# A post-norm transformer layer on eight cores: deferred Hadamard step, four weight buffers, bn_stats in the norms

## The chip, the cores and the metric

The kernel runs on the eight cores of one Trainium2 chip. Every core runs the same program on its own 1024 of the 8192 token rows; the cores exchange nothing. The metric is the device time of the slowest core in microseconds (us). Cores 0 to 3 lie on one die, cores 4 to 7 on the other. The granted clock that the profile gives for TensorE (PE) is a share of full speed: 1.00 is 2.4 GHz, 0.50 is 1.2 GHz.

## The reference, cut to what matters

```python
def _layernorm(x, axis=-1, eps=1e-5):
    m = jnp.mean(x, axis=axis, keepdims=True)
    v = jnp.var(x, axis=axis, keepdims=True)
    return (x - m) / jnp.sqrt(v + eps)
...
# B, T, D = 2, 4096, 2048; 16 heads of 128 share one key and one value head; H = 8192
# attention: causal without the diagonal, softmax, output projection with Wo and bo
x = _layernorm(x + attn(x), axis=-1)
up_gate = jnp.einsum('bsd,hd->bsh', x, W1)
up_lin = jnp.einsum('bsd,hd->bsh', x, W3)
hidden = jax.nn.silu(up_gate) * up_lin
hidden = fwht(hidden)          # Walsh-Hadamard transform over the 8192 hidden units
out = jnp.einsum('bsh,dh->bsd', hidden, W2)
x = _layernorm(x + out, axis=-1)
```

## The kernel before, in words

All five engines get an instruction list that Python code writes in program order; each engine runs its list strictly in that order, and a list entry can wait for counters of other engines. There is no scheduler, so what stands first in the code stands first in the queue. `em.op("t", ...)` adds to TensorE, `"v"` to VectorE (DVE), `"s"` to ScalarE (ACT), `"g"` and `"y"` to the DMA queues of GpSimd (POOL) and SyncE (SP). All matmuls go through the helper `MM` at line 177, so the profile shows every matmul as L177. `GA` is one large on-chip array that holds nearly all tiles; `pb` are the eight PSUM banks of 128x512.

The work per core, in order of time:

- **Projections and attention** (to about 1437 us). Between them the kernel transforms W2 by a 64-point Hadamard matrix and writes it to the DRAM tensor `W2P` (`p0_step`, lines 206 to 243). The change leaves this alone.
- **Output projection** (lines 474 to 500), which adds its result to the input rows in `R`, eight row blocks of 128x2048.
- **First layer norm** (lines 513 to 579), one row block `k` after another. DVE takes a sum over 2048 columns (L517), four squares of 512 columns with four sums (L522, L525) and seven one-column operations (to L542). ACT takes Ln and Exp (L544, L547) for the reciprocal root, DVE two more one-column operations, ACT normalizes the block (L554), casts it (L561), and TensorE transposes it in 16 pieces that ACT copies out (L573).
- **Gate and up matmuls** (lines 594 to 646), the FFN stage below. 64 passes `tau`, each over 128 hidden units. A pass has 32 matmuls with W1 into two gate banks and 32 with W3 into two up banks; even passes use banks 0 to 3, odd ones 4 to 7. For each half `th` of the 1024 rows ACT then takes silu of the gate bank (L626), DVE multiplies by the up bank into `hbuf` (L629), TensorE multiplies by the 128-point Hadamard matrix `H128` back into the gate bank (the profile names these matmuls `pb<-GA,CB`), and ACT writes the scaled result into `hid` (L640). All this stands in the list before the matmuls of the next pass.
- **Down projection** (lines 661 to 703). Two groups `tg` of four row blocks, two halves `dh` of the output columns: four sweeps, each over 64 slices of `W2P`. A slice is 256 KB, is loaded by SP (L666) into one of two buffers `w2pb`, and feeds eight matmuls, one for each PSUM bank. The load of a slice waits until the slice two before it has been used. At a sweep's end SP loads four pieces of the spilled norm output (L689, `X1S`), and DVE adds them to the banks (L694).
- **Second layer norm** (lines 704 to 760) after each group: the same arithmetic as the first (L711 to L748), normalization on ACT (L751), and the store of the output block on SP (L757). SP's list holds the stores of group 0 ahead of the slice loads of group 1.

Of the kernel before, what the change touches and what calls it, by code (L numbers as in the profile page):

```python
# [78 lines left out]
def build_program():  # L79
# [26 lines left out]
    with contextlib.ExitStack() as stack:  # L106
# [9 lines left out]
        LNS = ent(nc.sbuf_tensor("LNS", [128, 16], F32))  # L116
# [49 lines left out]
        lnsq = vf(O_LNSQ, 512)  # L166
        lnsq2 = vf(O_LNSQ2, 512)
# [344 lines left out]
        lnsq_rd = None  # L512
        for k in range(J):
            st = LNS[:, (k % 2) * 8:(k % 2) * 8 + 8]
            Rk = R[:, k * 2048:k * 2048 + 2048]
            w0 = _mx(oproj_done[k], ln_done[k - 2] if k >= 2 else None)
            a1 = em.op("v", lambda e, Rk=Rk, st=st: e.reduce_sum(st[:, 0:1], Rk, axis=AX.X),  # L517
                       waits=_mx(w0))
            sq_toks = []
            prev = lnsq_rd  # L520
            for cc in range(4):
                aq = em.op("v", lambda e, Rk=Rk, cc=cc: e.tensor_mul(  # L522
                    lnsq, Rk[:, cc * 512:cc * 512 + 512], Rk[:, cc * 512:cc * 512 + 512]),
                    waits=_mx(w0, prev))
                ar = em.op("v", lambda e, st=st, cc=cc: e.reduce_sum(  # L525
                    st[:, 1 + cc:2 + cc], lnsq, axis=AX.X), waits=_mx(aq))
                prev = ar
                sq_toks.append(ar)
            lnsq_rd = prev
            a3 = em.op("v", lambda e, st=st: e.tensor_add(st[:, 1:2], st[:, 1:2], st[:, 2:3]),  # L530
                       waits=_mx(*sq_toks))
            a4 = em.op("v", lambda e, st=st: e.tensor_add(st[:, 3:4], st[:, 3:4], st[:, 4:5]),
                       waits=_mx(*sq_toks))
            a5 = em.op("v", lambda e, st=st: e.tensor_add(st[:, 1:2], st[:, 1:2], st[:, 3:4]),
                       waits=_mx(a3, a4))
            a6 = em.op("v", lambda e, st=st: e.tensor_scalar_mul(st[:, 0:1], st[:, 0:1], 1.0 / D),
                       waits=_mx(a1))
            a7 = em.op("v", lambda e, st=st: e.tensor_scalar_mul(st[:, 1:2], st[:, 1:2], 1.0 / D),
                       waits=_mx(a5))
            a8 = em.op("v", lambda e, st=st: e.tensor_mul(st[:, 2:3], st[:, 0:1], st[:, 0:1]),  # L540
                       waits=_mx(a6))
            a9 = em.op("v", lambda e, st=st: e.tensor_sub(st[:, 1:2], st[:, 1:2], st[:, 2:3]),  # L542
                       waits=_mx(a7, a8))
            b1_ = em.op("s", lambda e, st=st: e.activation(st[:, 3:4], st[:, 1:2], AF.Ln,  # L544
                                                           bias=EPSB[:, 1:2]),
                        waits=_mx(a9, tEPS))
            b2_ = em.op("s", lambda e, st=st: e.activation(st[:, 4:5], st[:, 3:4], AF.Exp,  # L547
                                                           scale=-0.5),
                        waits=_mx(b1_))
            b3_ = em.op("v", lambda e, st=st: e.tensor_mul(st[:, 5:6], st[:, 0:1], st[:, 4:5]),  # L550
                        waits=_mx(b2_, a6))
# [42 lines left out]
        hid_w0 = _mx(tSpill, tAT, p0_done)  # L594
        for tau in range(64):
# [6 lines left out]
            mmg = mml = None  # L602
            for c in range(DC):
                for th in range(2):
                    pg = pb[base + th]
                    mmg = em.op("t", lambda e, pg=pg, sl=sl, c=c, th=th: MM(
                        e, pg[:], w1b[sl][:, c * 128:c * 128 + 128],
                        x1T[:, c * 1024 + th * 512:c * 1024 + th * 512 + 512],
                        c == 0, c == DC - 1),
                        waits=_mx(tl1, tX1T, ffn_ps_rd[base + th]) if c == 0 else (),  # L610
                        inc=(c == DC - 1 and th == 1))
            for c in range(DC):
                for th in range(2):
# [6 lines left out]
                        inc=(c == DC - 1 and th == 1))  # L620
            w1_rd[sl] = mmg
            w3_rd[sl] = mml
            tvms = []
            for th in range(2):
# [3 lines left out]
                    waits=_mx(mmg, silu_rd[sl] if th == 0 else None))  # L628
# [3 lines left out]
                    waits=_mx(ts_, mml, hbuf_rd[sl] if th == 0 else None))  # L632
                tvms.append(tvm)
                ffn_ps_rd[base + 2 + th] = tvm
                mh = em.op("t", lambda e, pg=pg, sl=sl, th=th: MM(
                    e, pg[:], H128, hbuf[sl][:, th * 512:th * 512 + 512], True, True),
                    waits=_mx(tvm, ts_))
                if th == 1:
                    hbuf_rd[sl] = mh
                ev = em.op("s", lambda e, pg=pg, tau=tau, th=th: e.activation(  # L640
                    hid[:, tau * 1024 + th * 512:tau * 1024 + th * 512 + 512],
                    pg[:], AF.Identity, scale=FW),
                    waits=_mx(mh, hid_w0 if tau == 0 else None))
                ffn_ps_rd[base + th] = ev
                hid_wr.append(ev)
            silu_rd[sl] = _mx(*tvms)
        tHID = _mx(*hid_wr)

        w2pb = [vb(O_C + i * 2048, 1024) for i in range(2)]
        x1rl = [vf(O_C + 4096 + i * 4096, 1024) for i in range(2)]  # L650
        outst = [vf(O_C + 12288 + i * 8192, 2048) for i in range(2)]
        w2_rd = [_mx(w1_rd[0], w3_rd[0], silu_rd[0], hbuf_rd[0]),
                 _mx(w1_rd[1], w3_rd[1], silu_rd[1], hbuf_rd[1])]
# [6 lines left out]
        lnsq2_rd = None  # L660
        for tg in range(2):
            for dh in range(2):
                mm_last = [None] * 4
                for tau in range(64):
                    sl = tau % 2
# [3 lines left out]
                                  p0_done if (tg == 0 and dh == 0 and tau < 2) else None))  # L669
# [34 lines left out]
            for tt in range(4):  # L704
                k = tg * 4 + tt
                sg = S1g[:, tt * 2048:tt * 2048 + 2048]
                st = LNS[:, (tt % 2) * 8:(tt % 2) * 8 + 8]
# [25 lines left out]
                a7 = em.op("v", lambda e, st=st: e.tensor_scalar_mul(st[:, 1:2], st[:, 1:2],
                                                                     1.0 / D),
                           waits=_mx(a5))
                a8 = em.op("v", lambda e, st=st: e.tensor_mul(st[:, 2:3], st[:, 0:1], st[:, 0:1]),
                           waits=_mx(a6))
                a9 = em.op("v", lambda e, st=st: e.tensor_sub(st[:, 1:2], st[:, 1:2], st[:, 2:3]),  # L738
                           waits=_mx(a7, a8))
# [154 lines left out]
```

How the kernel before makes its waits and increments, by code:

```python
            def run(eng):  # L769
                lastw = {}
                def wait_tok(sc, val):
                    if sc in "gy":
                        n = val // 16
                        l = (n - 1) % NL
                        lv = 16 * ((n - 1) // NL + 1)
                        key = (sc, l)
                        if lastw.get(key, -1) < lv:
                            eng.wait_ge(lanes[sc][l], lv)
                            lastw[key] = lv
                    else:
                        if lastw.get(sc, -1) < val:
                            eng.wait_ge(sems[sc], val)
                            lastw[sc] = val
                for fn, ws, tok in em.ops[eng_char]:
                    if ANALYZE is not None:
                        ANALYZE(eng_char, fn, ws, tok)
                    for (sc, val) in ws:
                        wait_tok(sc, val)
                    if tok is not None and tok[0] in "gy":
                        n = tok[1] // 16
                        if n > NL:
                            wait_tok(tok[0], 16 * (n - NL))
                    ins = fn(eng)
                    if tok is not None:
                        if tok[0] in "gy":
                            n = tok[1] // 16
                            ins.then_inc(lanes[tok[0]][(n - 1) % NL], 16)
                        else:
                            ins.then_inc(sems[tok[0]], 1)
```

## Time and profile before

| what | value |
|---|---|
| median of 3 runs | 3850.34 us (3843.12 to 3856.62) |
| profiled execution, its own time | 3857.93 us |
| its span on the slowest core (core 0) | 3856.3 us |
| spans of the eight cores | 3823.5 to 3856.3 us |
| mean granted clock, cores 0 to 3 / 4 to 7 (medians) | 0.818 / 0.833 |
| PE busy | 2794.3 us, 72% of the span |
| chain that ended last: PE / DMA / DVE / ACT | 60% / 18% / 8% / 8% |

The chain that ended last follows the work back from the last instruction and says what each step waited for. 60% of it is matmuls; the DMA share is mostly loads of `W2P` slices (8% of the span) and stores of `W2P` (7%). Busy time alone doesn't say what a stage costs, since the stages have different limits, so the rows further down go by stage.

### The profile page before, as it was taken

Reading aid. Unit: us, or ns where it says so; the run is one execution under the profiler, and the core shown is the slowest. Engines: PE = TensorE matmul, PEld = TensorE weight load, DVE = VectorE, ACT = ScalarE, POOL = GpSimd, SP = SyncE. Lnnn points to the kernel's source line nnn. Section 1 sums busy time; section 2 is a strip of 40 time slices with the busy share of each in tenths; the row PEclk is TensorE's granted clock in tenths of the full one; section 3 lists DMA queues with packets and bytes.
Section 4 is the critical chain, followed back from the end, with each engine's and each line's share of the span. In section 5 each row is a group of like instructions: output and inputs, shape, how many; then the busy total and the mean of one; then the engine's idle time right before and its main releaser. Section 6 shows DMA issues by size and latency. Waiting matters only on the chain.

```text
span 3856.3 us, 29251 instructions; the slowest of 8 cores (3823.5 to 3856.3 us)
## 1 busy us (share of the span) xinstructions
PE 2794.3 (72%) x9884; PEld 988.6 (26%) x10080; DVE 727.4 (19%) x1064; ACT 767.9 (20%) x1387; POOL 150.6 (4%) x280
## 2 busy tenths in 40 slices
PE   4788567777787777845888888888888776727672
PEld 1223111111121212212333333333333322202220
DVE  0111454432323222253000000000000000040004
ACT  1112233444444441134111111111111000010001
POOL 1000000000000000000000000000000000000000
PEclk8678566777788888876888888888888999969896
DMA  6432411111100112322111111111111133323332
GB/s 187 136 109 68 130 49 39 38 28 33 33 22 27 28 41 90 116 77 88 54 51 55 50 54 55 55 55 54 51 55 50 54 112 112 109 93 109 104 108 94
DMA packets 96470, 276.78 MB, mean 72 GB/s; under 512 B 11716, under 2 KB 11844, under 8 KB 91976
## 3 DMA queue, kind: packets, MB, share of 16 engines
q0 software_dynamic: 34512, 139.48, 12.3%
q1 hardware_dynamic: 61816, 135.43, 11.1%
q8 instruction: 86, 1.41, 0.2%
q14 instruction: 56, 0.46, 0.0%
HBM read 224.54 MB, written 50.33 MB: 71 GB/s over the span
## 4 chain that ended last, share of the span: by engine, by line
PE 60%; DMA 18%; DVE 8%; ACT 8%; issue 6%; DVEq 0%; SPq 0%; ACTq 0%; POOL 0%; POOLq 0%
PE pb L177 60%; DMA GA<-W2P 8%; DMA W2P<-GA 7%; DVE GA L629 2%; ACT GA L228 2%; DMA GA<-X1S 2%; DVE GA L232 2%; ACT GA L409 2%; DVE pb L406 1%; ACT GA L640 1%; ACT GA L626 1%; DMA GA<-XBT 1%; DVE LNS L719 1%; DVE GA L716 1%; DVE LNS L711 0%
## 5 line engine op out<-in xcount | busy, mean ns | idle before, releaser
L177 PE MATMUL pb<-GA 128*128 128x512 bf16 x8382 | 2285.4, 415 | 371.9 <-DMA GA<-W2P 210.2
L177 PEld LDWEIGHTS pb<-GA 128*128 128x128 bf16 x8576 | 856.4, 103 | 1734.9 <-issue 1085.0
L177 PE MATMUL pb<-GA,CB 64*64 64x512 bf16 (+2 forms) x1214 | 522.2, 447 | 534.0 <-DVE GA L232 227.3
L409 ACT ACTIVATE GA<-pb 128x512 bf16<-128x512 f32 x576 | 340.9, 597 | 544.6 <-PE pb L177 423.0
L177 PEld LDWEIGHTS pb<-GA,CB 128*1 128x1 bf16 (+2 forms) x1216 | 109.3, 95 | 927.0 <-issue 925.8
L629 DVE TENSOR_TENSOR GA<-GA,pb 128x512 bf16<-128x512 f32 x128 | 88.1, 688 | 1191.7 <-PE pb L177 1068.8
L232 DVE CAST GA<-pb 64x512 bf16<-64x512 f32 x256 | 164.5, 678 | 378.6 <-DMA W2P<-GA 198.9
L640 ACT ACTIVATE GA<-pb 128x512 bf16<-128x512 f32 x128 | 76.4, 597 | 594.6 <-PE pb L177 594.6
L228 ACT CAST GA<-pb 64x512 bf16<-64x512 f32 x256 | 136.8, 578 | 265.3 <-PE pb L177 193.8
L626 ACT ACTIVATE GA<-pb 128x512 f32<-128x512 f32 x128 | 76.0, 594 | 515.6 <-PE pb L177 515.6
L406 DVE TENSOR_TENSOR pb<-pb,GA 128x512 f32<-128x512 f32 x128 | 89.0, 698 | 423.8 <-PE pb L177 419.8
L694 DVE TENSOR_TENSOR GA<-pb,GA 128x512 f32<-128x512 f32 x32 | 20.6, 686 | 683.0 <-DMA GA<-X1S 683.0
L214 POOL DMA_DIRECT2D GA<-W2T x128 | 66.3, 518 | 1530.5 <-PE pb L177 1520.3
L425 DVE RECIPROCAL RR<-RR 1x512 f32<-1x512 f32 x32 | 106.9, 3341 | 3.7 <-DVE RR L421 0.5
L177 PE MATMUL pb<-CB,GA 128*128 128x128 bf16 x160 | 33.3, 259 | 86.9 <-ACT GA L561 56.7
L740 ACT ACTIVATE LNS<-LNS,EPSB 128x1 f32<-128x1 f32 x8 | 2.4, 294 | 412.7 <-DVE LNS L738 412.7
L740 ACT ACT_TABLE_LOAD x1 | 1.3, 1283 | 351.7 <-DVE LNS L738 351.7
L598 POOL DMA_DIRECT2D GA<-W1S x64 | 34.0, 532 | 879.0 <-PE pb L177 762.1
L493 DVE TENSOR_TENSOR GA<-pb,GA 128x512 f32<-128x512 f32 x32 | 22.1, 692 | 178.7 <-PE pb L177 178.7
L340 ACT ACTIVATE GA<-pb,BQ 128x512 bf16<-128x512 f32 x32 | 20.3, 684 | 156.2 <-PE pb L177 156.2
L600 POOL DMA_DIRECT2D GA<-W3S x64 | 34.0, 531 | 398.0 <-PE pb L177 388.9
L451 DVE TENSOR_TENSOR GA<-pb,GA 128x512 bf16<-128x512 f32 x32 | 22.1, 692 | 116.2 <-ACT GA L447 116.2
(59 smaller groups left out, 435.1 us busy)
## 6 DMA issues: line engine op xcount, KB each, us to landing
GA<-W2P SPq DMA_DIRECT2D x256, 256.0 KB, 2.6
GA<-W2T POOLq DMA_DIRECT2D x128, 256.0 KB, 3.8
W2P<-GA SPq DMA_DIRECT2D x128, 256.0 KB, 4.0
GA<-W1S POOLq DMA_DIRECT2D x64, 512.0 KB, 3.8
GA<-W3S POOLq DMA_DIRECT2D x64, 512.0 KB, 3.8
GA<-XBT POOLq DMA_DIRECT2D x8, 2048.0 KB, 12.9
GA<-WQS POOLq DMA_DIRECT2D x4, 2048.0 KB, 9.3
GA<-XOWN SPq DMA_DIRECT2D x1, 8192.0 KB, 31.2
```

Of the source, the lines that this page charges most:

```text
L177: return e.matmul(out, lhsT, rhs, start=start, stop=stop, skip_group_check=True)
L214: tl = em.op("g", lambda e, wi=wi, src=src: e.dma_start(wi[0:64, :], src), waits=_mx(p0_state["wi_rd"][sl], tCB))
L228: te = em.op("s", lambda e, ps=ps, q4=q4: e.copy(p0_st[0:64, q4 * 512:q4 * 512 + 512], ps[0:64, :]), waits=_mx(tm, p0_state["st_rd"]))
L232: te = em.op("v", lambda e, ps=ps, q4=q4: e.tensor_copy(p0_st[0:64, q4 * 512:q4 * 512 + 512], ps[0:64, :]), waits=_mx(tm, p0_state["st_rd"]))
L406: dep = em.op("v", lambda e, qp=qp, q4=q4: e.tensor_add(qp[:], qp[:], maskP[:, q4 * 512:q4 * 512 + 512]), waits=_mx(mm, tMask))
L409: texp = em.op("s", lambda e, qp=qp, slot=slot: e.activation(pbuf[slot], qp[:], AF.Exp, scale=SC), waits=_mx(dep, pbuf_rd[slot]))
L425: r2 = em.op("v", lambda e: e.reciprocal(RR[0:1, 512:1024], RR[0:1, 0:512]), waits=_mx(r1))
L626: ts_ = em.op("s", lambda e, pg=pg, sl=sl, th=th: e.activation(silu[sl][:, th * 512:th * 512 + 512], pg[:], AF.Silu), waits=_mx(mmg, silu_ ...
L629: tvm = em.op("v", lambda e, pl=pl, sl=sl, th=th: e.tensor_mul(hbuf[sl][:, th * 512:th * 512 + 512], silu[sl][:, th * 512:th * 512 + 512], ...
L640: ev = em.op("s", lambda e, pg=pg, tau=tau, th=th: e.activation(hid[:, tau * 1024 + th * 512:tau * 1024 + th * 512 + 512], pg[:], AF.Ident ...
L716: aq = em.op("v", lambda e, sg=sg, cc=cc: e.tensor_mul(lnsq2, sg[:, cc * 512:cc * 512 + 512], sg[:, cc * 512:cc * 512 + 512]), waits=_mx(w ...
L719: ar = em.op("v", lambda e, st=st, cc=cc: e.reduce_sum(st[:, 1 + cc:2 + cc], lnsq2, axis=AX.X), waits=_mx(aq))
```

## The change

Three things change; all else stays.

1. **Deferred Hadamard step.** The two Hadamard matmuls of a pass and the two ACT copies behind them are put into a function (`make_p4fin`) that is called after the 64 gate and up matmuls of the next pass. The gate and up matmuls now also signal each of their two banks apart (`g_toks`, `l_toks`).
2. **Four slice buffers.** The down projection has four buffers `w2pb` instead of two. The first four loads now wait for the last users of all the FFN buffers, of both parities.
3. **bn_stats.** In both layer norms the sums, squares and most one-column operations are replaced by four `bn_stats` of 512 columns and one `bn_aggr`.

```diff
-        LNS = ent(nc.sbuf_tensor("LNS", [128, 16], F32))
+        LNS = ent(nc.sbuf_tensor("LNS", [128, 64], F32))
...
             for cc in range(4):
-                aq = em.op("v", lambda e, Rk=Rk, cc=cc: e.tensor_mul(
-                    lnsq, Rk[:, cc * 512:cc * 512 + 512], Rk[:, cc * 512:cc * 512 + 512]),
-                    waits=_mx(w0, prev))
-                ar = em.op("v", lambda e, st=st, cc=cc: e.reduce_sum(
-                    st[:, 1 + cc:2 + cc], lnsq, axis=AX.X), waits=_mx(aq))
...
+                aq = em.op("v", lambda e, Rk=Rk, st=st, cc=cc: e.bn_stats(
+                    st[:, cc * 6:cc * 6 + 6], Rk[:, cc * 512:cc * 512 + 512]),
+                    waits=_mx(w0) if cc == 0 else ())
+                sq_toks.append(aq)
+            ag = em.op("v", lambda e, st=st: e.bn_aggr(st[:, 24:26], st[:, 0:24]),
                        waits=_mx(*sq_toks))
...
-            w1_rd[sl] = mmg
-            w3_rd[sl] = mml
+            w1_rd[sl] = g_toks[1]
+            w3_rd[sl] = l_toks[1]
+            if p4_pend[0] is not None:
+                p4_pend[0]()
+                p4_pend[0] = None
...
-                    waits=_mx(mmg, silu_rd[sl] if th == 0 else None))
+                    waits=_mx(g_toks[th], silu_rd[sl] if th == 0 else None))
...
-                    waits=_mx(ts_, mml, hbuf_rd[sl] if th == 0 else None))
+                    waits=_mx(ts_, l_toks[th], hbuf_rd[sl] if th == 0 else None))
...
+            def make_p4fin(sl=sl, base=base, tau=tau, tvms=tuple(tvms),
+                           tss=tuple(tss)):
+                def fin():
+                    for th in range(2):
+                        pg = pb[base + th]
+                        mh = em.op("t", lambda e, pg=pg, sl=sl, th=th: MM(
+                            e, pg[:], H128, hbuf[sl][:, th * 512:th * 512 + 512],
+                            True, True),
+                            waits=_mx(tvms[th], tss[th]))
+                        if th == 1:
+                            hbuf_rd[sl] = mh
+                        ev = em.op("s", lambda e, pg=pg, tau=tau, th=th: e.activation(
+                            hid[:, tau * 1024 + th * 512:tau * 1024 + th * 512 + 512],
+                            pg[:], AF.Identity, scale=FW),
+                            waits=_mx(mh, hid_w0 if tau == 0 else None))
+                        ffn_ps_rd[base + th] = ev
+                        hid_wr.append(ev)
+                return fin
+            p4_pend[0] = make_p4fin()
+        p4_pend[0]()
...
-        w2_rd = [_mx(w1_rd[0], w3_rd[0], silu_rd[0], hbuf_rd[0]),
-                 _mx(w1_rd[1], w3_rd[1], silu_rd[1], hbuf_rd[1])]
+        p5w0 = _mx(w1_rd[0], w1_rd[1], w3_rd[0], w3_rd[1],
+                   silu_rd[0], silu_rd[1], hbuf_rd[0], hbuf_rd[1])
+        w2_rd = [p5w0] * NW2
...
-                    sl = tau % 2
+                    sl = taug % NW2
+                    taug += 1
```

How the lists change at the places that the prediction speaks of. On TensorE, around the end of the second gate and up pass: before, the Hadamard matmuls of banks 4 and 5 follow the pass that filled these banks, and the next pass begins in banks 0 and 1.

```order
L177 MATMUL pb6<-GA 128x512
L177 MATMUL pb7<-GA 128x512
L177 MATMUL pb4<-GA,CB 128x512 [waits semV,semS]
L177 MATMUL pb5<-GA,CB 128x512 [waits semV,semS]
L177 MATMUL pb0<-GA 128x512 [waits semG4]
L177 MATMUL pb1<-GA 128x512
```

In the changed kernel, at the same place:

```order
L175 MATMUL pb6<-GA 128x512
L175 MATMUL pb7<-GA 128x512
L175 MATMUL pb0<-GA,CB 128x512 [waits semV,semS]
L175 MATMUL pb1<-GA,CB 128x512 [waits semV,semS]
L175 MATMUL pb0<-GA 128x512 [waits semG4,semS]
L175 MATMUL pb1<-GA 128x512 [waits semS]
```

The Hadamard matmuls are now those of the pass before, in banks 0 and 1, and the next pass begins in just these banks: its first two matmuls have each a wait for ACT (semS) that they did not have.

On ACT, the same passes; before (L626 is the silu, L640 the copy into `hid`):

```order
L626 ACTIVATE GA<-pb4 128x512 [waits semT]
L640 ACTIVATE GA<-pb4 128x512 [waits semT]
L626 ACTIVATE GA<-pb5 128x512
L640 ACTIVATE GA<-pb5 128x512 [waits semT]
L626 ACTIVATE GA<-pb0 128x512 [waits semT,semV]
```

In the changed kernel (L637 is the copy, L614 the silu):

```order
L637 ACTIVATE GA<-pb0 128x512 [waits semT,semY1,semY2]
L637 ACTIVATE GA<-pb1 128x512 [waits semT]
L614 ACTIVATE GA<-pb4 128x512
L614 ACTIVATE GA<-pb5 128x512
L637 ACTIVATE GA<-pb4 128x512 [waits semT]
```

The two copies of the pass before stand first, side by side, and the two silus of the pass behind them.

On SP, the first slice loads of the down projection, before:

```order
L666 DMA GA<-W2P 128x1024 [waits semT,semV,semY3]
L666 DMA GA<-W2P 128x1024 [waits semT,semV,semY4]
L666 DMA GA<-W2P 128x1024 [waits semT,semY5]
L666 DMA GA<-W2P 128x1024 [waits semT,semY6]
L666 DMA GA<-W2P 128x1024 [waits semT,semY7]
```

In the changed kernel:

```order
L669 DMA GA<-W2P 128x1024 [waits semT,semV,semY3]
L669 DMA GA<-W2P 128x1024 [waits semY4]
L669 DMA GA<-W2P 128x1024 [waits semY5]
L669 DMA GA<-W2P 128x1024 [waits semY6]
L669 DMA GA<-W2P 128x1024 [waits semT,semY7]
```

Before, the third load already waits for TensorE; now the first four go together, and the fifth is the first to wait for a slice to be used.

## Rows read from the trace of the kernel before

**Rows 1.** Windows by stage, core 0: FFN stage, then the four down sweeps.
```profile
1791.00:3056.80 1265.80, 1047.63 (x4140) 441.60 (x4224) 88.11 (x128) 147.18 (x257) 65.85 (x124) 0.88 0.17 53
3056.80:3209.80 153.00, 120.65 (x502) 45.96 (x512) 0.54 (x1) 0.00 (x0) 0.00 (x0) 0.99 0.38 112
3226.50:3381.60 155.10, 121.10 (x502) 46.23 (x512) 0.55 (x2) 0.00 (x0) 0.00 (x0) 0.99 0.38 109
...
3452.00:3613.00 161.00, 120.75 (x501) 46.98 (x512) 0.64 (x2) 0.00 (x0) 0.00 (x0) 0.98 0.37 105
3630.20:3787.10 156.90, 120.01 (x502) 47.24 (x512) 0.84 (x2) 0.00 (x0) 0.00 (x0) 0.98 0.37 107
```

**Rows 2.** Waits of the FFN stage, core 0: who waited for whom.
```profile
PE pb L177 <- DVE GA L629: 210.9, 126, 3.7
```

**Rows 3.** Timeline of one FFN pass, core 0: start, us, engine, operation.
```profile
2202.20 0.38 PE L177 MATMUL pb<-GA,CB 128*128 128x512 bf16 x1 [1.05 <-DVE GA L629]
2202.68 0.60 ACT L640 ACTIVATE GA<-pb 128x512 bf16<-128x512 f32 x1 [7.68 <-PE pb L177]
2203.17 0.59 ACT L626 ACTIVATE GA<-pb 128x512 f32<-128x512 f32 x1
...
2205.18 16.47 PE L177 MATMUL pb<-GA 128*128 128x512 bf16 x63
...
2210.27 10.89 PEld L177 LDWEIGHTS pb<-GA 128*128 128x128 bf16 x51 [0.25 <-issue]
```

**Rows 4.** Timeline of the FFN stage, PE of core 2.
```profile
2199.91 13.97 PE L177 MATMUL pb<-GA 128*128 128x512 bf16 x64
```

**Rows 5.** Timeline of the end of the FFN stage, core 0.
```profile
3055.56 0.38 PE L177 MATMUL pb<-GA,CB 128*128 128x512 bf16 x1 [2.22 <-DVE GA L629]
3056.03 0.60 ACT L640 ACTIVATE GA<-pb 128x512 bf16<-128x512 f32 x1 [1.51 <-PE pb L177]
3056.78 5.26 PE L177 MATMUL pb<-GA 128*128 128x512 bf16 x16 [0.84 <-ACT GA L640]
```

**Rows 6.** Chain that ended last, in a down sweep, core 0.
```profile
3232.93 1.90 PE pb L177 x8
...
3234.95 2.59 DMA GA<-W2P
```

**Rows 7.** Windows of 20 us in the second down sweep: core 2, then core 0.
```profile
3250.00:3270.00 20.00, 17.18 (x62) 5.92 (x61) 0.00 (x0) 0.00 (x0) 0.00 (x0) 0.81 0.34 100
...
3250.00:3270.00 20.00, 15.88 (x69) 6.03 (x68) 0.00 (x0) 0.00 (x0) 0.00 (x0) 1.00 0.38 107
```

**Rows 8.** The second down sweep, PE of core 2: one slice, then all matmuls.
```profile
3238.13 2.26 PE L177 MATMUL pb<-GA 128*128 128x512 bf16 x8 [0.34 <-DMA GA<-W2P]
...
L177 PE MATMUL pb<-GA x405: 421/437/438, 3229.7 to 3359.8; 128*128 128x512 bf16 x135
```

**Rows 9.** Timeline of the second layer norm of group 0, core 0.
```profile
3421.78 2.28 DVE L711 TENSOR_REDUCE LNS<-GA 128x1 f32<-128x2048 f32 x1
...
3424.76 0.69 DVE L719 TENSOR_REDUCE LNS<-GA 128x1 f32<-128x512 f32 x1
...
3431.28 0.16 DVE L738 TENSOR_TENSOR LNS<-LNS 128x1 f32<-128x1 f32 x1
...
3432.56 2.28 DVE L711 TENSOR_REDUCE LNS<-GA 128x1 f32<-128x2048 f32 x1
3432.79 2.09 ACT L751 ACTIVATE GA<-GA,LNS 128x2048 f32<-128x2048 f32 x1 [0.67 <-DVE LNS L748]
...
3452.04 1.01 PE L177 MATMUL pb<-GA 128*128 128x512 bf16 x2 [70.46 <-DMA GA<-W2P]
```

**Rows 10.** Timeline of the first layer norm, second row block, core 0.
```profile
1703.12 0.16 DVE L542 TENSOR_TENSOR LNS<-LNS 128x1 f32<-128x1 f32 x1
...
1704.03 0.43 ACT L573 CAST GA<-pb 128x128 bf16<-128x128 f32 x2 [0.33 <-PE pb L177]
1704.36 0.30 ACT L544 ACTIVATE LNS<-LNS,EPSB 128x1 f32<-128x1 f32 x1
```

More of the change, by code:

```diff
@@ L532, in build_program @@
[L532 to L539, printed above, removed]
@@ L545, in build_program @@
+                sq_toks.append(aq)
+            ag = em.op("v", lambda e, st=st: e.bn_aggr(st[:, 24:26], st[:, 0:24]),
+                       waits=_mx(*sq_toks))
+            b1_ = em.op("s", lambda e, st=st: e.activation(st[:, 26:27], st[:, 25:26], AF.Ln,
                                                            bias=EPSB[:, 1:2]),
-                        waits=_mx(a9, tEPS))
-            b2_ = em.op("s", lambda e, st=st: e.activation(st[:, 4:5], st[:, 3:4], AF.Exp,
+                        waits=_mx(ag, tEPS))
@@ L548, in build_program @@
+            b2_ = em.op("s", lambda e, st=st: e.activation(st[:, 27:28], st[:, 26:27], AF.Exp,
                                                            scale=-0.5),
                         waits=_mx(b1_))
-            b3_ = em.op("v", lambda e, st=st: e.tensor_mul(st[:, 5:6], st[:, 0:1], st[:, 4:5]),
-                        waits=_mx(b2_, a6))
-            b4_ = em.op("v", lambda e, st=st: e.tensor_scalar_mul(st[:, 6:7], st[:, 5:6], -1.0),
+            b3_ = em.op("v", lambda e, st=st: e.tensor_mul(st[:, 28:29], st[:, 24:25], st[:, 27:28]),
+                        waits=_mx(b2_))
@@ L610, in build_program @@
                         waits=_mx(tl1, tX1T, ffn_ps_rd[base + th]) if c == 0 else (),
-                        inc=(c == DC - 1 and th == 1))
+                        inc=(c == DC - 1))
+                    if c == DC - 1:
+                        g_toks[th] = mmg
             for c in range(DC):
@@ L619, in build_program @@
                         waits=_mx(tl3, ffn_ps_rd[base + 2 + th]) if c == 0 else (),
-                        inc=(c == DC - 1 and th == 1))
-            w1_rd[sl] = mmg
-            w3_rd[sl] = mml
+                        inc=(c == DC - 1))
+                    if c == DC - 1:
+                        l_toks[th] = mml
+            w1_rd[sl] = g_toks[1]
[3 more added lines that the diff above has]
+                p4_pend[0] = None
             tvms = []
+            tss = []
             for th in range(2):
@@ L631, in build_program @@
                     silu[sl][:, th * 512:th * 512 + 512], pl[:]),
[L632 removed]
+                    waits=_mx(ts_, l_toks[th], hbuf_rd[sl] if th == 0 else None))
                 tvms.append(tvm)
+                tss.append(ts_)
                 ffn_ps_rd[base + 2 + th] = tvm
[L635 to L637 removed]
@@ L638, in build_program @@
[L638 to L645, printed above, removed]
-            silu_rd[sl] = _mx(*tvms)
-        tHID = _mx(*hid_wr)
-        w2pb = [vb(O_C + i * 2048, 1024) for i in range(2)]
@@ L654, in build_program @@
+            p4_pend[0] = make_p4fin()
+        p4_pend[0]()
+        p4_pend[0] = None
+        tHID = _mx(*hid_wr)
+        NW2 = 4
+        w2pb = [vb(O_C + i * 2048, 1024) for i in range(NW2)]
+        x1rl = [vf(O_C + 8192 + i * 4096, 1024) for i in range(2)]
+        outst = [vf(O_C + 16384 + i * 8192, 2048) for i in range(2)]
+        p5w0 = _mx(w1_rd[0], w1_rd[1], w3_rd[0], w3_rd[1],
+                   silu_rd[0], silu_rd[1], hbuf_rd[0], hbuf_rd[1])
+        w2_rd = [p5w0] * NW2
         x1rl_rd = [None, None]
@@ L668, in build_program @@
                         waits=_mx(w2_rd[sl],
-                                  p0_done if (tg == 0 and dh == 0 and tau < 2) else None))
+                                  p0_done if (tg == 0 and dh == 0 and tau < NW2) else None))
                     tok = None
@@ L733, in build_program @@
[L733 to L739, printed above, removed]
@@ L740, in build_program @@
-                b1_ = em.op("s", lambda e, st=st: e.activation(st[:, 3:4], st[:, 1:2], AF.Ln,
+                    aq = em.op("v", lambda e, sg=sg, st=st, cc=cc: e.bn_stats(
+                        st[:, cc * 6:cc * 6 + 6], sg[:, cc * 512:cc * 512 + 512]),
+                        waits=_mx(w0) if cc == 0 else ())
+                    sq_toks.append(aq)
+                ag = em.op("v", lambda e, st=st: e.bn_aggr(st[:, 24:26], st[:, 0:24]),
+                           waits=_mx(*sq_toks))
+                b1_ = em.op("s", lambda e, st=st: e.activation(st[:, 26:27], st[:, 25:26], AF.Ln,
@@ L748, in build_program @@
-                b4_ = em.op("v", lambda e, st=st: e.tensor_scalar_mul(st[:, 6:7], st[:, 5:6], -1.0),
+                b3_ = em.op("v", lambda e, st=st: e.tensor_mul(st[:, 28:29], st[:, 24:25], st[:, 27:28]),
+                            waits=_mx(b2_))
+                b4_ = em.op("v", lambda e, st=st: e.tensor_scalar_mul(st[:, 29:30], st[:, 28:29], -1.0),
                             waits=_mx(b3_))
```

59 lines of the change are left out of this document (12 added, 47 removed).

## The prediction

> **What bounds the kernel now.** I cut the span of core 0, the slowest, into stages (windows by stage; in such a row stand the stretch, its length, the busy time and count of PE, weight loads, DVE, ACT, POOL, then the granted clock, the DMA share and GB/s). The change touches the FFN stage, 1265.8 us, the four down sweeps, 153.0 + 155.1 + 161.0 + 156.9 = 626.0 us [rows 1], and the layer norms.
>
> Next the waits of the FFN stage: PE waits 210.9 us for L629, DVE's multiply [rows 2], 3.3 us in each of 64 passes of 1265.8 / 64 = 19.78 us. A pass seen close up: the first Hadamard matmul at 2202.20, the next pass's matmuls only at 2205.18, because silu, multiply and Hadamard of this pass stand in between. Then 63 matmuls take 16.47 us. The last 51 weight loads of these take 10.89 us, 0.214 apart; the first twelve or so are twice as slow, which is the level of 1.2 GHz: PE fell to it in the pause and came back to 2.4 GHz in the run that followed [rows 3]. A pass that did not fall took 13.97 us for 64 [rows 4], a pitch of (13.97 - 0.38) / 63 = 0.216 us at full clock.
>
> Then the chain of a down sweep: eight matmuls 1.90 us, load 2.59 us, about 0.2 us between them, for two slices [rows 6]. With two buffers a slice is loaded only when the slice two before it is used, so two slices take 4.7 us, one 2.35; 64 of these are 150 us, nearly all of a sweep. PE is bound by the latency of a load, not by the rate: the DMA engines are 0.38 busy [rows 1].
>
> **Deferred Hadamard step.** The matmuls are the same 64 + 2 a pass; the pause for silu and multiply goes, as both have a whole pass to run in. What is late next is the new wait: the next pass starts in the banks that the Hadamard matmuls have just written, so its first matmul of each bank waits for that bank's copy by ACT. Behind it on PE everything is queued. From the rows: first Hadamard matmul at 0, its copy begins 0.48 later, ACT's next operation starts 0.49 after that and takes 0.59 [rows 3], and PE starts 0.15 after a copy's end [rows 5]. So the second bank's first matmul starts at 0.48 + 0.49 + 0.60 + 0.15 = 1.72. Without the wait it would start three pitches after 0. ACT has nothing else to do then: the silus stand behind the copies. Bounds of this break: nothing (the copy hidden altogether) to the 3.3 us of now.
>
> What a pass costs then hangs on the clock. I take it from a place where PE runs with the least pauses in this trace: in the second sweep cores 2 and 3 stood at a granted clock of 0.81, core 0 at 1.00 with the same work in the same 20 us [rows 7]. The 0.81 is neither of the two levels; it began when these cores restarted after the pause between sweeps one and two. There eight matmuls take 2.26 us, the last of them 0.44 [rows 8], a pitch of (2.26 - 0.44) / 7 = 0.260 us. The changed kernel runs 66 of 66 matmuls nearly without a pause, on all cores at once, for a thousand us. If two cores fall at the present load, I hold it likelier than not that the slowest core sits at 0.81 through both stages.
>
> The Trainium skill speaks against the full gain here: "TensorE: Matmul & The Clock Gate", Part 1, says that once three cores of a die run dense matmuls a peak-current limiter takes the whole die to 13/16 of its clock while the load lasts. 13/16 is the 0.81 of the rows, but the trace doesn't bear out the whole die: core 0 shares a die with core 2. For the time of the slowest core either reading gives the forecast below, and only if no core fell would it be the second rival.
>
> At 0.81: 66 x 0.260 = 17.16, break 1.72 - 3 x 0.260 = 0.94, pass 18.10, 64 passes 1158 us. To this come some 2 us for the start at 1.2 GHz and the end of the stage. Before, the down projection starts 1.2 us after the last Hadamard matmul [rows 5], its first slices long loaded. Now two Hadamard pairs and two silus stand at the end, and the first loads wait for the last Hadamard matmul: from the last up matmul about 0.5 (copy starts) + 4 x 0.49 (four ACT operations) + 0.69 + 0.25 + 0.7 (multiply, Hadamard pair) = 4.1, then load 2.6 and 0.3 of issue: 7.0 us. FFN stage 1167, a gain of **99 us** (at full clock: pass 66 x 0.216 + 1.07 = 15.33, stage 990, gain 276).
>
> **Four buffers.** A buffer's cycle is load 2.6 us [rows 6] plus 0.2 plus its own eight matmuls, and it comes round after four slices. At 0.260 a slice is 2.08 us, four are 8.3; at 0.216 it is 1.73, four are 6.9. The cycle is 4.9 or 4.5, so the load is hidden, until it takes over 6.0 (5.0) us. The rate goes to 256 KB in 2.08 us, 126 GB/s; by the 0.38 share at 109 GB/s [rows 1] that is 0.44 (0.53 at full clock). A sweep is then 512 x 0.260 = 133.1 us and some 2 us for the slow start, as 16 matmuls take 5.26 us where 16 x 0.216 are 3.5 [rows 5]. Four sweeps 540, a gain of **86 us** (at full clock 4 x 112.6 = 450, gain 176). The reload of `X1S` and the 16.7 us between sweeps [rows 1] stay, but the reload is issued two slices earlier: an estimate of 1 us a sweep, **4 us**.
>
> **bn_stats.** The trace has none. It reads 512 columns as L719 does: 0.69 us [rows 9], which I take. From below 0.16, as a one-column operation; from above 1.4, two passes over the columns. One row block of the second norm now takes 3432.56 - 3421.78 = 10.78 us, of which 1.28 run from the last one-column operation, L738, on to the next block [rows 9]. After: 4 x 0.69 + 0.1 + 1.28 = 4.14 (bn_aggr in the place of L738), 6.64 less. All of it is on the path: SP's list holds the stores of group 0 ahead of the next slice loads, so PE waits 70.46 us [rows 9]; and after group 1 the norm is the end of the program. 2 x 4 x 6.64 = **53 us**. ACT's normalization, 2.09 us [rows 9], fits beside the next block's 2.8 us.
>
> In the first norm only the first block gains. From the second on, Ln stands on ACT behind the transposes' copies: it starts at 1704.36, right after the copy that began at 1704.03, while DVE's last operation began at 1703.12 [rows 10]. Faster statistics wait there longer. Gain **7 us**. With the bounds of bn_stats both norms together give 60 us, 17 more or 26 less.
>
> **The sum.** 99 + 86 + 4 + 53 + 7 = 249 us from the profiled execution's 3857.9: 3609. The median of the runs is 7.6 us below that execution, so the forecast is **3601 us**. Its own range is 3550 to 3660: break and bn_stats as bounded, and a core that is at 1.00 for a part.
>
> **Rivals.**
> *Clock in between.* Cores fall late or come back: core 2 was at 1.00 in the first sweep and at 0.81 in the second. Halfway, about 3470.
> *Full clock on all cores.* Six of eight cores were at 1.00 here, and the FFN passes run at it for 14 us on end [rows 4]. Against it: two fell with PE under more pauses than there will be. Gain 276 + 176 + 4 + 60 = 516: 3334.
> *The new wait drops the clock.* If PE fell to 1.2 GHz in each break, as it does in the pause now, each pass would lose about 12 x 0.21 = 2.6 us: 166 us, 3767 with the forecast's clock. Against it: the waits of the sweeps (0.34 us in rows 8) leave the clock as it is, and the break is one of some 1 us in 18, where the pause now is 3.3.
> *Slower than before: the clock falls further.* 64 x 66 + 4 x 512 = 6272 matmuls lie on the path. The 249 us are lost when each takes 0.040 more, at a pitch of 0.30 us, a clock of about 0.72; at 1.2 GHz throughout (0.427) the time would be 3601 + 6272 x 0.167 = 4648. In favour: 0.50 is a level that the clock does take; against it: in the trace PE is at it only after pauses.
> That the change doesn't do what it says: the loads could stay late if four in flight slow each other to over 6.0 us; the sweeps would gain nothing, 3687 (3601 + 86). The DMA share speaks against it.
>
> **How the numbers follow.** Forecast 0.58, clock in between 0.20, full clock 0.12, the new wait dropping the clock or late loads 0.05, slower 0.03, and no change 0.02 for gains that cancel. Faster by over 0.3%, which is about what a measurement of this kernel can tell: 0.95; within 0.3%: 0.02; slower: 0.03. The range, 3340 to 3670, takes in the forecast's own, the cases in between and the edge of full clock, some 8 in 10.
>
> **What would show it.** In the FFN stage PE's wait for DVE is gone and one for ACT (the copy) has come, about 1 us a pass; passes of 18.1 us with a granted clock of 0.81, or 15.3 at 1.00. In the sweeps PE no longer waits for slices. PE's idle stretch between groups falls from 70 us to about 44. In the first norm the blocks from the second on still follow each other as now, set by ACT. Wrong would be: loads that land late, passes with a fall to 1.2 GHz, or stages at a clock other than 0.81 on the slowest core, which moves the time most.

## The result and the profile after

| | before | after |
|---|---|---|
| median of 10 runs | 3861.96 us | 3321.57 us |
| profiled execution / its span | 3857.93 / 3856.3 us | 3310.47 / 3308.9 us |
| chain that ended last, PE / DMA / DVE / ACT | 60 / 18 / 8 / 8% | 70 / 12 / 5 / 8% |

The ratio of after to before is 0.8623, 95% interval [0.8602, 0.8643]: 13.8% less time. Executions in which the cores of one die, or of both, ran at a visibly lower mean clock (with after two of the ten, 3568.72 and 3584.97 us) occur with most of the kernels here and are left out of all ratios, on both sides. The forecast was 3601 us. What came is near its rival "full clock on all cores", 3334 us, and 12 us below it.

The mean granted clock of the eight cores stands first, since the forecast hung on it. All are alike:

```profile
core 0: 3308.9 us, clock 0.862
...
core 2: 3304.5 us, clock 0.863
...
core 7: 3290.5 us, clock 0.866
```

The windows by stage answer to [rows 1], with the same columns: FFN stage, then the four sweeps, core 0.

```profile
1756.20:2741.20 985.00, 928.05 (x4139) 408.89 (x4223) 82.39 (x128) 133.72 (x257) 65.52 (x124) 1.00 0.22 68
2741.20:2853.90 112.70, 112.17 (x502) 50.50 (x512) 1.11 (x2) 0.00 (x0) 0.00 (x0) 0.98 0.50 150
2870.50:2983.40 112.90, 112.35 (x502) 50.59 (x512) 1.48 (x3) 0.00 (x0) 0.00 (x0) 0.98 0.49 148
3024.60:3137.30 112.70, 111.91 (x501) 50.52 (x512) 1.16 (x2) 0.00 (x0) 0.00 (x0) 0.98 0.52 149
3154.80:3267.20 112.40, 111.87 (x502) 50.45 (x512) 1.61 (x3) 0.00 (x0) 0.00 (x0) 0.98 0.49 147
```

The FFN stage went from 1265.8 to 985.0 us at a clock of 1.00, and each sweep is 112.7 us where it was 153 to 161. In a sweep PE is busy 99% of the time. Core 2, which was at 0.81 in [rows 7], now has a clock of 1.00 in the FFN stage and in the first two sweeps:

```profile
2000.00:2400.00 400.00, 380.61 (x1726) 166.76 (x1725) 33.42 (x52) 53.78 (x104) 27.48 (x52) 1.00 0.22 69
2744.00:2850.00 106.00, 106.00 (x493) 48.04 (x491) 0.28 (x1) 0.00 (x0) 0.00 (x0) 1.00 0.54 152
2880.00:2970.00 90.00, 90.00 (x419) 40.79 (x418) 0.00 (x0) 0.00 (x0) 0.00 (x0) 1.00 0.55 153
```

The wait of PE for DVE's multiply [rows 2] is gone from the passes (2.8 us of it remain at the stage's end); in its place stands the wait for the copy (us in total, times, longest):

```profile
PE pb L175 <- ACT GA L637: 40.0, 62, 1.4
```

The timeline of one pass, core 0, answers to [rows 3]:

```profile
2213.75 0.59 PE L175 MATMUL pb<-GA,CB 128*128 128x512 bf16 x2
2214.22 1.08 ACT L637 ACTIVATE GA<-pb 128x512 bf16<-128x512 f32 x2 [13.23 <-PE pb L175]
2214.97 14.24 PE L175 MATMUL pb<-GA 128*128 128x512 bf16 x63 [0.62 <-ACT GA L637]
2215.19 1.10 ACT L614 ACTIVATE GA<-pb 128x512 f32<-128x512 f32 x2
2215.97 1.28 DVE L617 TENSOR_TENSOR GA<-GA,pb 128x512 bf16<-128x512 f32 x2 [14.02 <-ACT GA L614]
2229.05 0.59 PE L175 MATMUL pb<-GA,CB 128*128 128x512 bf16 x2
```

A pass is 2229.05 - 2213.75 = 15.30 us. PE stands for 0.62 us while ACT copies the first bank, and the 63 matmuls behind take 14.24 us, not 16.47: no slow first dozen. Silu and multiply now lie beside the next matmuls.

The second norm of group 0 answers to [rows 9]:

```profile
3004.53 2.46 DVE L716 BATCH_NORM_STATS2 LNS<-GA 128x6 f32<-128x512 f32 x4
...
3007.09 0.26 DVE L720 BATCH_NORM_AGGREGATE LNS<-LNS 128x2 f32<-128x24 f32 x1
...
3008.48 2.46 DVE L716 BATCH_NORM_STATS2 LNS<-GA 128x6 f32<-128x512 f32 x4
...
3024.60 1.01 PE L175 MATMUL pb<-GA 128*128 128x512 bf16 x2 [41.18 <-DMA GA<-W2P]
```

A block takes 3008.48 - 3004.53 = 3.95 us instead of 10.78, and PE waits 41.18 us instead of 70.46. In the first norm the second block's Ln still stands behind the last copy, as in [rows 10], though DVE has long been done:

```profile
1661.60 0.26 DVE L520 BATCH_NORM_AGGREGATE LNS<-LNS 128x2 f32<-128x24 f32 x1
...
1669.43 0.43 ACT L551 CAST GA<-pb 128x128 bf16<-128x128 f32 x2 [0.33 <-PE pb L175]
1669.76 0.30 ACT L522 ACTIVATE LNS<-LNS,EPSB 128x1 f32<-128x1 f32 x1
```

### The profile page after: what moved, and what is told of

It is laid out like the page before. It is cut to its first block, busy times and chain, and to the rows that moved or that the text cites. A ratio compares the mean times of both kernels' runs of the same rounds, so it can differ in the third digit from the quotient of the medians.

```text
span 3308.9 us, 29022 instructions; the slowest of 8 cores (3290.5 to 3308.9 us)
## 1 busy us (share of the span) xinstructions
PE 2607.9 (79%) x9884; PEld 965.0 (29%) x10080; DVE 628.0 (19%) x888; ACT 754.6 (23%) x1387; POOL 150.0 (5%) x280
## 4 chain that ended last, share of the span: by engine, by line
PE 70%; DMA 12%; ACT 8%; DVE 5%; issue 5%; ACTq 0%; DVEq 0%; SPq 0%; POOL 0%; POOLq 0%
PE pb L175 70%; DMA W2P<-GA 9%; ACT GA L226 3%; DVE GA L230 2%; ACT GA L407 2%; DMA GA<-X1S 1%; DVE pb L404 1%; ACT GA L637 1%; DMA GA<-XBT 1%; DVE LNS L716 1%; ACT GA L551 1%; ACT GA L532 1%; ACT GA L539 0%; DVE GA L697 0%; DMA GA<-W2P 0%
## 5 line engine op out<-in xcount | busy, mean ns | idle before, releaser
L175 PE MATMUL pb<-GA 128*128 128x512 bf16 x8382 | 2123.2, 396 | 247.6 <-ACT GA L407 61.3
L175 PEld LDWEIGHTS pb<-GA 128*128 128x128 bf16 x8576 | 833.7, 100 | 1485.7 <-issue 662.2
L175 PE MATMUL pb<-GA,CB 64*64 64x512 bf16 (+2 forms) x1214 | 496.5, 433 | 332.2 <-DVE GA L230 228.1
L407 ACT ACTIVATE GA<-pb 128x512 bf16<-128x512 f32 x576 | 340.8, 597 | 542.5 <-PE pb L175 428.0
L637 ACT ACTIVATE GA<-pb 128x512 bf16<-128x512 f32 x128 | 69.6, 595 | 840.8 <-PE pb L175 840.8
L614 ACT ACTIVATE GA<-pb 128x512 f32<-128x512 f32 x128 | 70.1, 612 | 0.0
L175 PEld LDWEIGHTS pb<-CB,GA 128*128 128x128 bf16 x160 | 15.4, 103 | 100.4 <-issue 96.3
```

The lines of the kernel that those rows point to most:

```text
L175: return e.matmul(out, lhsT, rhs, start=start, stop=stop, skip_group_check=True)
L407: texp = em.op("s", lambda e, qp=qp, slot=slot: e.activation(pbuf[slot], qp[:], AF.Exp, scale=SC), waits=_mx(dep, pbuf_rd[slot]))
L614: ts_ = em.op("s", lambda e, pg=pg, sl=sl, th=th: e.activation(silu[sl][:, th * 512:th * 512 + 512], pg[:], AF.Silu), waits=_mx(g_toks[th] ...
```

## The experiments

Two theories stood. P: the clock stays at 1.00, and the gain is the rival's terms as they were worked out. D: density lowers the clock, and a run without falls was chance. Rivals for single terms are named in the expectations. Where a ratio is turned into us, 3850.34 us is taken for before.

**The deferred step alone** (before, with part 1 of the change).

```diff
+            if p4_pend[0] is not None:
+                p4_pend[0]()
+                p4_pend[0] = None
...
+            p4_pend[0] = make_p4fin()
```

> The kernel before with the deferred Hadamard step alone (two slice buffers, old norm arithmetic). Theory P (pause and clock: the wait for the multiply goes, and with it the falls to 1.2 GHz): FFN stage from 1266 us to about 985, as in the changed kernel, total about 3570. Rival D (density: PE that pauses less is granted 0.81): FFN stage about 1167, total about 3750, with a granted clock of 0.81 in the FFN stage on the slowest core.

Measured: 3563.1 us, 0.925 [0.9224, 0.9275], 287 us by the medians. A window of its FFN stage, slowest core, with 66 matmuls in 15.3 us:

```profile
1800.00:2200.00 400.00, 378.45 (x1692) 166.85 (x1726) 33.40 (x52) 53.73 (x104) 27.59 (x52) 1.00 0.23 69
```

P holds: in this profile the passes stand at 1.00 on all eight cores. D is out, as the denser passes alone did not lower the clock.

**bn_stats alone** (before, with part 3 of the change).

```diff
+                aq = em.op("v", lambda e, sg=sg, st=st, cc=cc: e.bn_stats(
+                    st[:, cc * 6:cc * 6 + 6], sg[:, cc * 512:cc * 512 + 512]),
...
+                ag = em.op("v", lambda e, st=st: e.bn_aggr(st[:, 24:26], st[:, 0:24]),
```

> The kernel before with bn_stats alone. My sum: 2 x 4 x 6.8 us in the second norm and 7 us in the first, 61 us less, about 3790. Rival (all sixteen row blocks gain alike, so that the first norm is bound by DVE too): 16 x 6.8 = 109 us less, about 3741.

Measured: 3786.5 us, 0.9836 [0.9819, 0.9852], or 63 us with 57 to 70. The two norm terms of the prediction are 60. PE's wait between the groups is the 41 us of after:

```profile
3407.20 1.01 PE L177 MATMUL pb<-GA 128*128 128x512 bf16 x2 [41.55 <-DMA GA<-W2P]
```

**Four buffers and bn_stats, passes as before** (after, with part 1 taken back).

```diff
-            p4_pend[0] = make_p4fin()
...
+                mh = em.op("t", lambda e, pg=pg, sl=sl, th=th: MM(
+                    e, pg[:], H128, hbuf[sl][:, th * 512:th * 512 + 512], True, True),
+                    waits=_mx(tvm, ts_))
```

> The changed kernel with the old gate and up passes: four slice buffers and bn_stats, no deferral. Against the run with bn_stats alone (3786.5 us) it shows the four buffers by themselves. Theory P (loads hidden, sweeps at full clock, 112.7 us each): 626 - 451 = 175 us less than that run, about 3611. Rival L (four loads in flight slow each other, sweeps bound by the rate): over 3650.

Measured: 0.9368 [0.9284, 0.9451], or 3607 us with 3575 to 3639, below rival L's 3650; the profiled execution took 3627.34. The four sweeps on PE of its slowest core:

```profile
3058.27 113.20 PE L175 MATMUL pb<-GA 128*128 128x512 bf16 x512 [3.09 <-DMA GA<-W2P]
3189.38 112.51 PE L175 MATMUL pb<-GA 128*128 128x512 bf16 x512 [17.91 <-DMA GA<-W2P]
3343.86 112.07 PE L175 MATMUL pb<-GA 128*128 128x512 bf16 x512 [41.97 <-DMA GA<-W2P]
3472.05 112.82 PE L175 MATMUL pb<-GA 128*128 128x512 bf16 x512 [16.11 <-DVE GA L675]
```

Each is one run of 512 matmuls without a wait. They sum to 450.6 us, 175 less than before, though the passes ahead are the old ones. The parts add up: 287 + 63 + 175 = 525 us, against 529 between the medians 3850.34 and 3321.57.

**Three buffers** (after).

```diff
-        NW2 = 4
+        NW2 = 3
```

> The changed kernel with three slice buffers instead of four. Theory P (a buffer's cycle of 2.6 + 0.2 + 1.73 = 4.5 us against three slices of 5.2 us): still hidden, no change, 3321. Rival (only four deep is deep enough): a stall of some tenths of a us in each of 256 slices, over 3345.

Measured: 3327.4 us, 0.8615 [0.8549, 0.8681], not told apart from after; the rival's 3345 us would be 0.8688, just outside. So it is the third buffer that hides nearly all of the load, since a cycle of 4.5 us fits into three slices of 1.73. Its cover is thin, as PE waits here and there in a sweep (50.9 us for slices in 11 waits from the first sweep on, where after has 44.5 in 3):

```profile
3251.91 28.55 PE L175 MATMUL pb<-GA 128*128 128x512 bf16 x125 [0.38 <-DMA GA<-W2P]
3281.93 1.89 PE L175 MATMUL pb<-GA 128*128 128x512 bf16 x8 [1.47 <-DMA GA<-W2P]
```

**Matmuls in the pause** (before; nothing of the change). Fourteen Hadamard matmuls whose results nobody reads keep PE busy while it waits for silu and multiply. This tells what the fall to 1.2 GHz costs by itself.

```diff
+            def fill(n):
+                for i in range(n):
+                    em.op("t", lambda e, pn=pb[nb]: MM(
+                        e, pn[:], H128, x1T[:, 0:512], True, True),
+                        waits=_mx(ffn_ps_rd[nb]) if i == 0 else (), inc=False)
+            fill(5)
...
+                if th == 0:
+                    fill(9)
```

> The kernel before with 14 matmuls more in each pass, 5 ahead of the first Hadamard matmul and 9 ahead of the second, that write into a bank which the next pass overwrites: the pause stays as long, but PE is not idle in it. Their results are thrown away. Theory P: PE no longer falls to 1.2 GHz in the FFN stage, a pass goes from 19.8 to about 17.9 us, 120 us less, about 3730. Rival (the fall costs nothing, only the pause does): no change or a little slower, 3850 to 3870. Rival D: the denser PE is granted 0.81, the pass 16.6 + 3.9 = 20.5, about 3900.

Measured: 3721.8 us, 0.9672 [0.9646, 0.9698], 126 us by the ratio. One pass on the slowest core:

```profile
2213.00 3.53 PE L177 MATMUL pb<-GA,CB 128*128 128x512 bf16 x15
2216.82 0.38 PE L177 MATMUL pb<-GA,CB 128*128 128x512 bf16 x1 [0.29 <-DVE GA L637]
2217.04 13.97 PE L177 MATMUL pb<-GA 128*128 128x512 bf16 x64
2230.85 3.54 PE L177 MATMUL pb<-GA,CB 128*128 128x512 bf16 x15
```

The path has the same silus and multiplies as before, yet a pass is 2230.85 - 2213.00 = 17.85 us instead of a mean of 19.78. The 64 matmuls behind take 13.97 us, the time of [rows 4]: PE no longer falls to 1.2 GHz. 64 x 1.93 = 124 us agrees with the 126. The 1.93 are a mean: in the trace of before most passes of core 0 fell for their first dozen matmuls (about 16.5 us for the run), some fell for less, and a dozen did not fall at all (13.97). Of the 4.48 us that the deferral takes from a pass, 1.93 are clock and 2.55 are pause.

**The Hadamard pair in mid-pass** (after). The deferred pair is issued between the gate and the up matmuls, so its copies have 32 matmuls to run beside.

```diff
+            if p4_pend[0] is not None:
+                p4_pend[0]()
+                p4_pend[0] = None
             for c in range(DC):
                 for th in range(2):
                     pl = pb[base + 2 + th]
...
-            if p4_pend[0] is not None:
-                p4_pend[0]()
-                p4_pend[0] = None
```

> The changed kernel with the deferred Hadamard matmuls moved from behind the next pass's 64 matmuls to between its gate and its up matmuls, so that ACT's copies have half a pass and the break at the pass's start goes. This is the densest FFN stage of all. Theory P: granted clock stays 1.00, pass 66 x 0.216 = 14.26 instead of 15.30, 67 us less than the changed kernel, about 3253. Rival D (density lowers the clock): 0.81 in the FFN stage, pass 17.2, about 3440.

Measured: 3253.6 us, 0.8452 [0.8435, 0.847]. The break is gone, and with PE 99.5% busy (rows of core 6, pass and window) the clock is still 1.00, on the other cores too:

```profile
2013.51 0.59 PE L175 MATMUL pb<-GA,CB 128*128 128x512 bf16 x2
2013.94 13.98 PE L175 MATMUL pb<-GA 128*128 128x512 bf16 x63
2027.75 0.59 PE L175 MATMUL pb<-GA,CB 128*128 128x512 bf16 x2
...
1800.00:2200.00 400.00, 398.05 (x1818) 181.33 (x1854) 35.97 (x56) 58.65 (x114) 30.26 (x57) 1.00 0.24 74
```

A pass is 14.24 us, 1.06 less; 64 x 1.06 = 68 us agrees with 3321.57 - 3253.6 = 68. It also measures the new wait of the change: 1.06 us a pass, where 1.07 was worked out.

**Early reload, stores on another queue** (after). The four `X1S` pieces of a sweep are loaded at slices 32 to 35 into four buffers, and the output stores go to POOL's queue.

```diff
+                    if 32 <= tau < 36:
+                        t4 = tau - 32
+                        txs.append(em.op("y", lambda e, k=tg * 4 + t4, dh=dh, t4=t4: e.dma_start(
+                            x1rl[t4], X1S[k][:, dh * 1024:dh * 1024 + 1024]),
+                            waits=_mx(tSpill, x1rl_rd[t4], outst_rd[0], outst_rd[1])))
...
-                to = em.op("y", lambda e, k=k, osl=osl: e.dma_start(OUT[k], outst[osl]),
+                to = em.op("g", lambda e, k=k, osl=osl: e.dma_start(OUT[k], outst[osl]),
```

> The changed kernel with the four X1S pieces of a sweep loaded in its middle into four buffers (the room of the output tiles) instead of one after another at its end, and the output stores on POOL's queue instead of ahead of the slice loads on SP's. Theory: PE's pauses of about 16.6 us after sweeps one and three go to about 1 us, the 41 us after sweep two too, since the norm of group 0 then runs beside sweep three, and the end after sweep four loses about 15: 16 + 40 + 16 + 15 = 87 us less, about 3234. Rival (the pauses are also DVE's additions and the slice loads at the sweep's start): half of it, about 3278.

Measured: 3248.3 us, 0.8418 [0.8377, 0.846]: 73 us less than after, not 87. The waits of PE in the four sweeps show the rest. First after, then this kernel (line waited for, us in total, times, longest):

```profile
PE pb L175 <- DMA GA<-W2P: 44.5, 3, 41.2
PE pb L175 <- DVE GA L697: 34.1, 2, 17.5
```

```profile
PE pb L175 <- DMA GA<-W2P: 15.3, 16, 3.1
PE pb L175 <- DVE GA L701: 4.4, 17, 0.8
```

The long waits between sweeps and groups went, 78.6 us down to 19.7. But slices now land late. Of the 15.3 us, 3.15 were there at the first sweep's start anyway; 9.3 come in mid-sweep, where the four reloads are issued between the slice loads, and 2.8 early in the third sweep, where the output stores of group 0 go out on POOL's queue. In both places the DMA engines are busy all the time, while in the ten us before the first they are at 0.54 (rows of core 4, the slowest: mid-sweep one, then early in sweep three; the last two numbers are the share of the DMA engines and GB/s):

```profile
2800.00:2810.00 10.00, 7.87 (x34) 2.96 (x33) 0.00 (x0) 0.00 (x0) 0.00 (x0) 1.00 0.99 318
...
2995.00:3005.00 10.00, 8.42 (x38) 3.58 (x38) 0.31 (x2) 2.90 (x4) 1.07 (x2) 1.00 1.00 327
```

So the slices share full DMA engines with the other transfers, on their own queue or on another; that the order on the one queue adds to it is not shown. Those 12 us are most of the 14 that are missing.

**All of it, and an edit of the first norm** (mid-pass, early reload, and the first norm's statistics of block k + 1 issued ahead of block k's copies, every second copy on DVE).

```diff
+            if k + 1 < J:
+                nxt = ln1_stats(k + 1)
...
-                ev = em.op("s", lambda e, pt=pt, k=k, c=c: e.copy(
+                ev = em.op("s" if c % 2 == 0 else "v", lambda e, pt=pt, k=k, c=c: (
+                    e.copy if c % 2 == 0 else e.tensor_copy)(
```

> The Hadamard matmuls in mid-pass (67 us less than the changed kernel), early reload and stores on POOL (87 us less), and in the first norm the statistics of block k+1 ahead of the copies of block k, with every second copy on DVE. The claim behind the last: after the change ACT sets the pace of the first norm, 11.5 us a block, so 7 x 3 = 20 us less when ACT's copies are halved. Theory: 3321 - 67 - 87 - 20 = 3147. Rival (DVE or TensorE sets the pace of the first norm): 3167.

Measured: 3176.7 us, 0.8236 [0.8195, 0.8276], the fastest of all. From the single gains 3321.6 - 68 - 73 = 3180, so the first norm gave little, and too little for the times to tell. The start of two blocks, and two pairs of transposes between them, on PE:

```profile
1670.12 0.39 PE L175 MATMUL pb<-CB,GA 128*128 128x128 bf16 x2 [3.87 <-ACT GA L544]
...
1673.80 0.43 PE L175 MATMUL pb<-CB,GA 128*128 128x128 bf16 x2 [0.35 <-DVE GA L558]
1674.61 0.39 PE L175 MATMUL pb<-CB,GA 128*128 128x128 bf16 x2 [0.38 <-DVE GA L558]
...
1680.32 0.39 PE L175 MATMUL pb<-CB,GA 128*128 128x128 bf16 x2 [3.83 <-ACT GA L544]
```

A block takes 10.2 us, where it was about 11.5: 7 x 1.3 = 9 us. Transposes and copies alternate in 0.81 us a pair with ACT and DVE in turn, where they took 0.77 with ACT alone in after: 16 transposes, 8 pairs, are 6.5 us. PE then waits 3.8 us more, for ACT's normalization and cast of the next block (2.09 and 1.90). So the copies on ACT were not the bound; taking half of them away left the round trip between PE and the copies. The 1.3 us fit the other half of the edit: in after Ln, Exp and two one-column operations lie between a block's last copy and the next normalization, 1669.76 to 1670.97 or 1.21 us, and here they run ahead of the copies.

## Why the prediction was wrong

The prediction had "faster" right and its size wrong: 249 us of gain where the medians show 529. Its terms against the profile, each as before minus after:

| term | forecast, clock 0.81 | rival, clock 1.00 | measured |
|---|---|---|---|
| FFN stage | 99 | 276 | 1265.8 - 985.0 = 280.8 |
| four sweeps | 86 | 176 | 626.0 - 450.7 = 175.3 |
| `X1S` reload | 4 | 4 | 16.7 + 17.2 - 16.6 - 17.5 = -0.2 |
| second norm | 53 | 53 | 70.4 - 41.2 between groups, 69.2 - 41.7 at the end = 56.7 |
| first norm | 7 | 7 | 108.3 - 101.1 = 7.2 |
| sum | 249 | 516 | 519.8 |

The remaining 28 us of the two profiled executions lie ahead of the first norm, in stages that the change leaves alone. They are no gain of the change: between the medians the difference is 19 us smaller. The trace of before has the place: cores 0 and 1 stood at a lower clock in the projections than the other six (rows in the last section), and core 0 comes to the first Ln of the first norm at 1692.40, cores 2 to 7 at 1661 to 1672.

**The step that failed** is the granted clock: "I take it from a place where PE runs with the least pauses in this trace", and so 0.81 for the slowest core through both stages. The two cores of [rows 7] were read as a response to load, so more load would take more cores. The profiles show otherwise: PE of all eight cores stands at 1.00 through an FFN stage at 94% busy, through sweeps at 99%, and in the mid-pass kernel at 99.5%. The row said that core 0 had 1.00 with the same work in the same 20 us; what differs between cores with the same work can't be a property of the work alone. That should have put the likeliest case at 1.00, with 0.81 as the disturbance. The mechanism by which the change works, and the pitch at full clock, needed no mending; the reload, 4 us, is a second and small miss.

The Trainium skill, "TensorE: Matmul & The Clock Gate", Part 1, which the prediction weighed, has a whole die at 13/16 once three of its cores run dense matmuls. The trace of after doesn't agree: four cores of each die do so for some 1000 us at 1.00.

**Point by point.**
- *Deferral.* At full clock a pass was worked out as 15.33 us and is 15.30; the break as 1.07, measured at 1.06 by taking it away. That PE falls to 1.2 GHz in the pause, and what it costs, is shown by the filled pause; that it would not fall in the break, by the 14.24 us of the 63 matmuls.
- *End of the FFN stage.* 7.0 us were expected from the last up matmul to the first down matmul. From the Hadamard matmuls right behind that up matmul, 2733.95, to the first down matmul, 2741.21, it is 7.3. The last 3.12 us of it are the wait for the slice, near the price of the load and its issue (2.6 + 0.3).
- *Four buffers.* 112.6 us a sweep at full clock, 112.4 to 112.9 measured. The loads are hidden; with one buffer less they nearly are.
- *Reload.* Two slices' earlier issue gave nothing. The four pieces of a sweep go through one buffer, so each load but the first waits for the additions of the piece before it: DVE waits 4.75, 3.90 and 4.28 us for the three after sweep one, and PE for the last addition, 16.61 us there and 17.52 after sweep three. Loads into four buffers in mid-sweep take these waits away; the run doesn't tell the earlier issue from the buffers.
- *Norms.* 0.69 us was taken for a bn_stats; four take 2.46, so 0.61 each in a row. A block is 3.95 instead of 4.14, and the term is 3.7 us larger. In the first norm's later blocks Ln stands behind ACT's copies as the prediction had it, but the copies go in step with PE's transposes.
- *Range and chances.* The range ended at 3340, 18 us above the time, because full clock had 0.12 and only its edge was taken in.

**Still open** is what made cores 2 and 3, and earlier 0 and 1, fall in the profile of before.

## What to carry to other kernels

When cores with the same work at the same time show different clocks, take the higher one for the forecast, and the lower one for a case of its own with its price. A pause of TensorE is to be priced twice: its own length, and the matmuls behind it at the lower level; here 1.93 of 4.48 us a pass were the second. A deferred step that writes into a bank needs a distance to the bank's next user that covers its copy: with none the break was 1.06 us a pass, with 32 matmuls between them it went altogether.

## What the runs showed of the hardware

The falls below full clock that remain in the compared profiles came to neighbouring cores two by two, while other cores did the same work without a fall. Cores 4 and 5 fell in the kernel with the passes as before, in a stage with PE 83% busy, while core 6 did the same work. The rows are core 4 early and late, then core 6 late (core 5 had 0.77 there):

```profile
2000.00:2100.00 100.00, 82.29 (x325) 34.48 (x330) 7.55 (x11) 11.40 (x20) 5.65 (x11) 0.88 0.18 53
2600.00:2700.00 100.00, 82.78 (x292) 33.20 (x297) 6.89 (x10) 10.80 (x19) 4.76 (x9) 0.78 0.17 53
```

```profile
2600.00:2700.00 100.00, 83.62 (x337) 35.05 (x335) 6.87 (x10) 11.74 (x21) 5.81 (x11) 0.88 0.17 53
```

In the kernel with all of it, cores 2 and 3 fell in the middle of the third sweep, after some 1200 us of FFN passes and sweeps at full clock; core 2, third and fourth sweep:

```profile
2900.00:3015.00 115.00, 112.68 (x461) 48.28 (x469) 9.18 (x23) 9.88 (x11) 2.14 (x4) 0.89 0.62 189
3040.00:3156.00 116.00, 115.20 (x434) 48.03 (x442) 0.00 (x0) 0.00 (x0) 0.00 (x0) 0.81 0.47 140
```

In each of these two profiles, and in that of before, the other two cores of the same die had fallen in the projections and come back: cores 6 and 7 with the passes as before (0.79 and 0.78), cores 0 and 1 with all of it (0.81 and 0.82), and cores 0 and 1 before (0.78 both), while the other six stood at 0.91 to 0.95. Core 0, then core 4, of before:

```profile
250.00:350.00 100.00, 90.13 (x307) 33.26 (x311) 10.35 (x17) 18.70 (x33) 5.24 (x10) 0.78 0.25 84
250.00:350.00 100.00, 88.15 (x354) 35.08 (x355) 12.80 (x20) 21.45 (x38) 6.25 (x12) 0.93 0.33 95
```

These three profiles are the ones with such a fall; in the other seven every core stands at 1.00 wherever its matmuls of the FFN stage and the sweeps follow each other without a pause.
